# Four-head attention in six steps a quad, and a moved gate product in the first expert stage

**Trace summary.** The page is one execution under the profiler, slowest core; times in us unless marked ns, Lnnn a source line. Parts: engine busy times, 40 slices in busy tenths (PEclk is TensorE's granted clock), DMA queues, the critical chain, the costliest instruction groups (busy, mean ns, idle before and its releaser), DMA issues. The chain is left out here.

```text
span 4062.3 us, 64442 instructions
## 1 busy us (share of the span) xinstructions
PE 3582.5 (88%) x21036; PEld 1987.6 (49%) x21036; DVE 2103.2 (52%) x5202; ACT 2288.0 (56%) x6447; POOL 630.1 (16%) x885
## 2 busy tenths in 40 slices
PE   2479989999999998997999989998788888888998
PEld 1257633333333333664447743332577777774444
DVE  1357644444444443453447745554566666664444
ACT  0047644444454444665547756665577777774443
POOL 4621000000000000000331100000333333330000
PEclk7679999999999999998999989999899999999999
DMA  8810000000000000111000000000000000000000
GB/s 227 239 70 0 0 1 0 0 0 0 0 0 0 0 0 1 22 24 17 0 0 0 0 1 1 0 0 1 1 0 0 0 0 0 0 0 8 17 17 20
DMA packets 66595, 67.89 MB, mean 17 GB/s; under 512 B 47444, under 2 KB 62036, under 8 KB 66260
## 3 DMA queue, kind: packets, MB, share of 16 engines
q1 hardware_dynamic: 53078, 33.10, 3.4%
q0 software_dynamic: 6144, 20.98, 1.9%
q10 hardware_dynamic: 7296, 12.85, 1.2%
HBM read 54.32 MB, written 6.29 MB: 15 GB/s over the span
## 5 line engine op out<-in xcount | busy, mean ns | idle before, releaser
L1018 ACT ACTIVATE f_hid<-psum 128x384 f32<-128x384 f32 x1024 | 425.0, 492 | 391.1 <-PE psum L921 389.9
L1100 DVE TENSOR_TENSOR f_xg<-psum,f_xa 128x384 f32<-128x384 f32 x512 | 284.7, 556 | 463.2 <-PE psum L909 458.9
L935 PE MATMUL psum<-f_hid,weights_b_sbuf 128*64 128x384 f32 x2048 | 416.4, 485 | 0.0
L921 PE MATMUL psum<-f_xg,f_folded 64*128 64x384 f32 x2048 | 400.9, 510 | 0.0
L2481 POOL TENSOR_SCALAR a_query_b<-a_query,weights_c_sbuf 128x384 f32<-128x384 f32 x256 | 314.4, 1248 | 488.9 <-DVE a_query L2390 488.9
L2356 ACT ACTIVATE a_prob<-psum,a_peak 128x192 f32<-128x192 f32 x768 | 313.0, 447 | 13.4 <-DVE a_peak L2435 13.4
L2232 PE MATMUL psum<-a_key,a_query_b 128*128 128x192 f32 x1536 | 279.4, 332 | 6.5 <-issue 6.2
L2232 PEld LDWEIGHTS psum<-a_key,a_query_b 128*128 128x128 f32 x1536 | 252.9, 191 | 41.2 <-issue 24.5
L921 PEld LDWEIGHTS psum<-f_xg,f_folded 64*128 64x128 f32 x2048 | 176.7, 186 | 196.8 <-issue 128.6
L909 PE MATMUL psum<-f_parts_t,f_pick 96*64 96x384 bf16 x1024 | 180.9, 349 | 67.0 <-DVE f_xg L1100 57.4
L909 PEld LDWEIGHTS psum<-f_parts_t,f_pick 96*64 96x64 bf16 x1024 | 57.0, 106 | 360.6 <-DVE f_xg L1100 213.8
(11 more groups left out here) (292 smaller groups left out, 7170.6 us busy)
## 6 DMA issues: line engine op xcount, KB each, us to landing
emb_image<-images ACTq DMA_DIRECT2D x8, 1568.0 KB, 19.4
emb_image<-images SPq DMA_DIRECT2D x8, 1568.0 KB, 17.8
a_z<-a_o SPq DMA_DIRECT2D x256, 24.0 KB
weights_c_sbuf<-pack_c SPq DMA_DIRECT2D x1, 4512.5 KB, 13.5
out<-f_tokens SPq DMA_DIRECT2D x64, 64.0 KB, 1.7
weights_b_sbuf<-pack_b SPq DMA_DIRECT2D x1, 2498.5 KB, 12.8
emb_gathered<-neighbours,emb_index POOLq DMA_INDIRECT x128, 7.3
out<-f_tokens SPq DMA_DIRECT2D x64, 32.0 KB, 1.9
```

Source lines behind the costliest of these rows:

```text
L921: nc.tensor.matmul(chip.psum[:, 2 * (e % 2) + b, 0:QN], folded[half, e * F0:(e + 1) * F0], xg[half, e % ring, :], start=True, stop=True).t ...
L935: last = nc.tensor.matmul(chip.psum[64 * b:64 * b + 64, 4, 0:QN], op["f0_w2"][:, e * D:(e + 1) * D], hid[:, e % ring, b, :], start=False, ...
L1018: last = nc.scalar.activation(hid[:, e % ring, b, :], chip.psum[:, 2 * (e % 2) + b, 0:QN], ACT.Relu)
L1100: nc.vector.tensor_tensor(xg[:, e % ring, :], chip.psum[:, 5, 0:QN], xa[:, u, :], ALU.mult).then_inc(xg_ready[e], 1)
```

**Old kernel.**

| | us |
|---|---|
| time, median of 3 (lowest to highest) | 4060.48 (4060.22 to 4061.62) |
| time of the profiled execution | 4064.08 |
| its span | 4062.3 |
| TensorE matmul busy | 3582.5 (88%) |
| ScalarE busy | 2288.0 (56%) |
| VectorE busy | 2103.2 (52%) |
| TensorE weight loads busy | 1987.6 (49%) |
| GpSimd busy | 630.1 (16%) |
| from 3100 to 3200 us, in the four-head attention: TensorE / ScalarE / VectorE / GpSimd busy | 89.8 / 73.8 / 65.1 / 37.7 |

**Task.**

```python
def _L0_ffn_ref(x, gate_w, gate_b, w1, b1, w2, b2, gamma, beta):   # 16 experts, 2 per token
    topk_vals, topk_idx = jax.lax.top_k(x @ gate_w + gate_b, 2)
    topk_w = jax.nn.softmax(topk_vals, axis=-1)
    h = jax.nn.relu(jnp.einsum('bsh,ehf->bsef', x, w1) + b1)
    expert_out = jnp.einsum('bsef,efh->bseh', h, w2) + b2
    sel = jnp.take_along_axis(expert_out, topk_idx[:, :, :, None], axis=2)
    y = x + jnp.sum(topk_w[..., None] * sel, axis=2)
    return (y - mu(y)) / jnp.sqrt(var(y) + 1e-05) * gamma + beta
...
def _L3_attn_ref(x, Wq, bq, Wk, bk, Wv, bv, Wo, bo):               # 4 heads of 16, N = 192
    q, k, v = heads(x @ Wq.T + bq), heads(x @ Wk.T + bk), heads(x @ Wv.T + bv)
    attn = jax.nn.softmax(jnp.einsum('bhnd,bhmd->bhnm', q, k) * 16 ** -0.5, axis=-1)
    out = jnp.einsum('bhnm,bhmd->bhnd', attn, v).transpose(0, 2, 1, 3).reshape(B, N, C)
    return out.astype(jnp.bfloat16).astype(jnp.float32) @ Wo.T + bo
...
h = h + _L0_ffn_ref(_layernorm(h), ...)
h = h + _L3_attn_ref(_layernorm(h), ...)
```

**Patch.** In the first expert stage the second of a group's two gate products comes after both output products instead of between them; VectorE gates one more expert between the score gap and its wait for the exponential, and ScalarE takes that exponential half a group earlier. The four-head attention is rebuilt in six steps a quad: two heads for the last 64 queries of both sequence pairs (steps 0 and 1), then two heads for the first 128 queries of each pair (steps 2 to 5). GpSimd masks the keys by head instead of spreading the queries, and the queries are the weights that TensorE loads. Three sets of two PSUM banks take turns; in a step the scaling is one step behind the scores, the transposes two and the product with the values three. The pieces that the engines run in each step:

```diff
 
     nc.vector.tensor_tensor(w["gap"][:, :], w["best2"][:, :], w["best1"][:, :], ALU.subtract).then_inc(gap_ready, 1)
+    if between:
+        between()
     dve.wait_ge(ratio_ready, it + 1)
     step(nc.vector.tensor_scalar(w["whole"][:, :], w["ratio"][:, :], 1.0, None, ALU.add))
     wait()
...
                         output(1 - u, q - 1, E0 - 2)
-                    spread_ahead(u, q, 2 * g + 4, more)
                     if g:
                         output(u, q, 2 * g - 1)
                     elif not at_start(q):
                         output(1 - u, q - 1, E0 - 1)
+                    spread_ahead(u, q, 2 * g + 4, more)
                     if g == 0 and more:
                         norm.average(pe, 1 - u, q + 1)
                     if g == 1 and more:
...
                     if g == 2 and not at_start(q):
                         post.squares(act, 1 - u, q - 1)
-                    if g == 5 and more:
-                        exponentiate(q + 1)
                     if g == 6 and more:
                         keep_gates(1 - u, q + 1)
                     keep_hidden(q, 2 * g)
...
                         post.logs(act, 1 - u, q - 1)
                         post.powers(act, 1 - u, q - 1)
+                    if g == 4 and more:
+                        exponentiate(q + 1)
                     keep_hidden(q, 2 * g + 1)
 
             norm.squares(act, 0, 0)
...
             def values(u, q):
...
+                weight = op["a3_wv"].rearrange("p (b g r e) -> p r b g e", b=2, g=2, r=2)
+                for pair in range(2):
+                    at = pair * T
+                    for rows, k, first, tokens, r in ((slice(0, P), 0, 0, P, 0), (slice(0, P), 2, 64, P, 1),
+                                                      (slice(0, 64), 1, 128, 64, 0), (slice(64, P), 1, 0, 64, 1)):
+                        last = nc.tensor.matmul(spare[rows, (3 * pair + k) * 64:(3 * pair + k + 1) * 64],
+                                                xn[:, u, at + first:at + first + tokens], weight[:, r, :, :, :],
+                                                start=True, stop=True)
                 last.then_inc(value_done, 1)
...
+            def score(u, q, s):
+                phase, g = s // 2, s % 2
+                if s == 0:
+                    pe.wait_ge(key_m_ready, q + 1)
+                before = earlier(u, q, s, 3)
                 if before:
...
+                    pe.wait_ge(prob_act[before[2]], before[1] + 1)
                     pe.wait_ge(prob_dve[before[2]], before[1] + 1)
...
+                pe.sem_inc(pe_passed, 1)
+                for pair in ((0, 1) if phase == 0 else (phase - 1,)):
+                    at = pair * T
+                    for b in range(2):
+                        half = slice(64 * b, 64 * b + 64)
+                        keys_of = key_m[half, u, 2 * g:2 * g + 2, at:at + T]
+                        if phase:
+                            last = nc.tensor.matmul(bank(s, b), query[half, u, at:at + main], keys_of, start=True, stop=True)
+                        else:
+                            last = nc.tensor.matmul(bank(s, b)[64 * pair:64 * pair + 64, :], query[half, u, at + main:at + T],
+                                                    keys_of, start=True, stop=True)
+                last.then_inc(scored[s], 1)
...
             def turn(step):
                 if step is None:
                     return
...
+                u, q, s = step
+                pe.wait_ge(even_dve[s], q + 1)
+                pe.wait_ge(even_act[s], q + 1)
+                pe.wait_ge(even_pool[s], q + 1)
+                for b in range(2):
+                    for k in range(3):
+                        probs = even[:, s % 3, b, :, :].rearrange("p h t -> p (h t)")[:, k * P:(k + 1) * P]
+                        last = nc.tensor.transpose(bank(s, b)[:, k * P:(k + 1) * P], probs, ident)
+                last.then_inc(prob_done[s], 1)
...
             def mixing(step):
...
+                if step is None or step[2] < 2:
...
+                pair, g = s // 2 - 1, s % 2
+                pe.wait_ge(prob_act[s], q + 1)
+                pe.wait_ge(prob_dve[s], q + 1)
+                if s == 2:
                     pe.wait_ge(value_ready, q + 1)
...
+                for k in range(3):
+                    for b in range(2):
+                        last = nc.tensor.matmul(chip.psum[64 * b:64 * b + 64, 6, pair * T:(pair + 1) * T],
+                                                value[:, u, pair, k, b, 64 * g:64 * g + 64],
+                                                prob_t[:, g, b, k, pair, :], start=(g == 0 and k == 0),
+                                                stop=(g == 1 and k == 2), skip_group_check=True)
+                last.then_inc(mixed[s], 1)
...
             def quad(u, q, more, more2):
...
+                for s in range(count):
+                    score(u, q, s)
+                    if s == 0 and more:
                         if not (isinstance(q, int) and q < 2):
                             pe.wait_ge(h_ready, q - 1)
                         queries(1 - u, q + 1)
...
+                    if s == 1 and more:
+                        keys(1 - u, q + 1)
+                    if s == 2 and more:
+                        values(1 - u, q + 1)
+                    if s == 3 and more2:
                         pe.wait_ge(value_ready, q + 2)
                         centre(q + 2)
...
+                    if s == 4 and more2:
+                        average(q + 2)
+                    if s == 5 and not at_start(q):
                         if more2:
                             pe.wait_ge(log_ready, q + 3)
+                        elif more:
+                            pe.wait_ge(value_ready, q + 2)
+                        else:
+                            pe.wait_ge(h_ready, q - 1)
                         leave(q - 1)
...
+                    turn(earlier(u, q, s, 2))
...
+            def keep_keys(q):
                 act.wait_ge(key_done, q + 1)
...
+                if not at_start(q):
+                    act.wait_ge(key_m_ready, q)
+                nc.scalar.activation(key[:, :], spare[:, 0:QN], ACT.Identity, bias=op["a3_bk"]).then_inc(key_ready, 1)
...
+            def keep_even(step):
+                if step is None:
+                    return
+                u, q, s = step
+                act.wait_ge(inverse_ready[s], q + 1)
+                nc.scalar.activation(even[:, s % 3, 1, 1, :], prob[:, s % 3, 1, 1, :], ACT.Copy,
+                                     scale=inverse[:, s % 3, 1, 1:2]).then_inc(even_act[s], 1)
...
             def quad(u, q, more, more2):
...
+                for s in range(count):
+                    keep_turned(earlier(u, q, s, 2))
+                    act.wait_ge(peak_ready[s], q + 1)
+                    for b in range(2):
+                        for h in range(2):
+                            last = nc.scalar.activation(prob[:, s % 3, b, h, :], bank(s, b)[:, h * T:(h + 1) * T], ACT.Exp,
+                                                        bias=peak[:, s % 3, b, h:h + 1],
+                                                        accum_out=total[:, s % 3, b, h:h + 1])
+                    last.then_inc(exp_ready[s], 1)
+                    keep_even(earlier(u, q, s, 1))
+                    if s == 1 and more:
+                        keep_keys(q + 1)
+                    if s == 2 and not at_start(q):
+                        round_mix(q - 1)
+                    if s == 3 and more2:
                         keep_centre(q + 2)
...
+                    if s == 4 and more2:
                         deviation(q + 2)
...
             def keep_turned(step):
                 if step is None:
                     return
...
+                u, q, s = step
+                phase, g = s // 2, s % 2
+                dve.wait_ge(prob_done[s], q + 1)
+                if not at_start(q):
+                    dve.wait_ge(mixed[s + 4 if s < 2 else s], q)
+                if phase:
+                    out = prob_t[:, g, 1, :, phase - 1, 0:main]
+                    turned = bank(s, 1).rearrange("p (k t) -> p k t", k=3)
+                else:
+                    out = prob_t[:, g, 1, :, :, main:T]
+                    turned = bank(s, 1).rearrange("p (k g t) -> p k g t", k=3, g=2)
+                nc.vector.tensor_copy(out, turned).then_inc(prob_dve[s], 1)
...
+            def make_even(step):
+                if step is None:
+                    return
+                u, q, s = step
+                dve.wait_ge(exp_ready[s], q + 1)
+                nc.vector.reciprocal(inverse[:, s % 3, :, :], total[:, s % 3, :, :]).then_inc(inverse_ready[s], 1)
+                dve.wait_ge(inverse_ready[s], q + 1)
+                for h in range(2):
+                    last = nc.vector.tensor_scalar(even[:, s % 3, 0, h, :], prob[:, s % 3, 0, h, :],
+                                                   inverse[:, s % 3, 0, h:h + 1], None, ALU.mult)
```

(186 more changed lines are left out.)

115 lines of the change are left out of this document (42 added, 73 removed).

**Effect.** Slower: a run takes 0.64% more time than it did.

The changed kernel takes 4086.75 us (median of 7 runs, 4072.33 to 4093.5), the kernel before 4060.22 us (4058.27 to 4063.52). The ratio is 1.0064, with a 95% interval of 1.0049 to 1.0079: slower by about 26 us. Two large moves stand behind this small one.

A forecast was written before the change was run, and what follows sets the result against it. It took TensorE to bound the first expert stage and the chain of exponentials, scaling, transposes and copies to bound the attention. 4060 - 60 + 35 = 4035 us, between 3975 and 4085, with 0.62 for faster.

The forecast's parts named there:

- 60 us off the first expert stage: First expert stage: moved gate product and earlier exponential remove TensorE's idle time, 60 us off, bounds 40 to 75.
- 35 us on the four-head attention: Four-head attention: six steps take 26.5 us a quad with slack against 25.4 before, so 32 quads cost about 35 us more.
- the price of the matmuls behind the waits: Attention steps: six transposes at 0.13, 0.8 us in all, and the average at 2 x 0.46.
- these three waits: Attention, three steps a quad: values cost about 2.1 us more, average 1.8, output projection 1.4, waiting for ScalarE's last pass.
- The chain without the clock: Attention: transposes, ScalarE's copy, exponentials and scaling take about 3.4 us a step with hand-overs, 20.4 a quad before extras.
- the saved score and value products bring nothing: Attention: fewer matmuls and copies gain nothing, as each head's chain of exponentials, scaling, transposes and copies binds, not TensorE.
- time that the modelled ends of matmuls hide: First expert stage: steadier issue of matmuls also frees time beyond the visible idle time; no separate size given.
- The wait for the gates' chain: First expert stage: some gain comes back as the gates' chain ends nearer to the transposition of the gates; no size given.
- the 57.4 us in which TensorE waits for VectorE's gating: First expert stage: 57.4 of 67.0 us idle before the gate product, blamed on only one output product between two gate products.
- The strongest way to the other side: Attention steps 0 and 1: small score products run two by two, hand-overs cost 0.1 more; quad 28 us, kernel about 4083; slower had 0.26.

**Why the prediction was wrong.**

It forecast 4035 us, faster, between 3975 and 4085, as 60 us off the first expert stage and 35 us on the four-head attention. Measured were 4086.75 us, slower by a ratio of 1.0064 (1.0049 to 1.0079).

**The main cause: the rebuilt attention lets TensorE stand still at three places in a quad, and behind most of these pauses its granted clock falls to half.** In the changed kernel the clock over the attention is 0.86, and it was 1.00 before. With the pauses filled by idle products (matmuls whose results nothing reads), and every wait as long as it was, the clock was 0.99, the stage 837 instead of 934 us, and the kernel took 3986.66 us, ratio 0.9821 (0.9805 to 0.9838) to the kernel before. So the half clock costs 0.0243 of 4060 us, about 99 us. Without it the change would have been faster.

**The step that failed** is the price of the matmuls behind the waits. Three small projections stand ahead of a step's transposes and wait for ScalarE: the values for the keys, the average for the centred squares, the output projection for the logarithm. The prediction found these three waits and set down what each holds up, but took the transposes at 0.8 us and the average's product at 0.9 us from rows at full clock, and put the cost of a lower clock at nothing: it never asked whether TensorE would stay at full clock with a pause of 1.0 to 1.6 us ahead of them. In a quad of the trace where the clock falls behind all three, they take 1.46 to 1.54 us and 1.65 us, and value products of 1.2 us take 1.9 to 2.2 us, while the granted clock goes down to 0.50. These products lie on the same chain as the waits, so the loss adds to the wait instead of hiding under it. The Trainium skill, page "TensorE: Matmul & The Clock Gate", section "A second HAM failure mode: psum-queue depth-cycling", tells of a kernel where short idle spells between groups of matmuls made the clock go to and fro between half and full; this trace agrees, with 0.50 behind pauses of 1.03, 1.56 and 1.39 us, which here are waits for ScalarE and not, as there, a cycling through PSUM banks.

**The chain without the clock was sized rightly.** The prediction gave the six steps 26.5 us a quad against 25.4 before, 35 us in all. With the pauses filled the attention took 837 us, against 810 in a kernel with the old attention and the same expert stage: 27 us more. A quad took 26.4 us there (from one quad's third step at 3215.53 to the next one's at 3241.89), and its terms came out too: a step without a wait took 3.4 us, as forecast, and the steps with the values, the average and the output projection 2.2, 1.3 and 1.5 us more, where the prediction had 2.1, 1.8 and 1.4; the step that waits for VectorE's value copies took 0.7 more, where it had 0.4. The prediction's reason why the saved score and value products bring nothing, that the old order was already bound by the chain of exponentials, scaling, transposes and copies, was not tested by itself.

**The waits themselves are the other part.** With the values, the average and the output projection put behind the transposes and value products of their steps, and the same 4458 matmul records in the stage, the attention took 785 us at a clock of 0.98 and the kernel 3938.73 us, ratio 0.9696 (0.968 to 0.9712). So neither six steps nor masked keys make the attention slow; the place of three small projections does, by the waits it makes and the clock that falls behind them.

**The first expert stage was right in its mechanism and too small in size.** The prediction took 60 us off, with 40 to 75 as bounds. With this part alone the kernel took 3963.75 us, ratio 0.9771 (0.9755 to 0.9787), 96 us less than the 4059.37 us of the kernel before beside it. The prediction counted the idle time that the page shows (67.0 us before the gate product, 2.5 us after). It named time that the modelled ends of matmuls hide, but gave it no price: the output products, which now follow one another in twos, fell from 416.4 to 373.4 us busy for the same 2048 records, 43.0 us. The wait for the gates' chain that it foresaw grew by 12.9 us (13.4 to 26.3). Together, 64.5 + 43.0 - 12.9 = 94.6 us. It also read the idle time partly wrong: it put the 57.4 us in which TensorE waits for VectorE's gating down to the single output product between two gate products, but in the trace they are two waits a quad, 1.52 and 0.28 us, and 32 x 1.80 = 57.6. At the longer one VectorE itself stands still until ScalarE has made the exponential. A quad of this stage took 34.30 us before (781.76 to 816.06) and 31.28 after (787.11 to 818.39); of these 3.02 us, 1.72 lie in the group of experts that held the longer pause and the rest in the others. No run made the two halves of this part singly, the moved gate product and the earlier exponential.

**The strongest way to the other side was the wrong one.** The prediction let the attention get to 28 us a quad and the kernel to 4083 us by small score products running two by two. In the trace the four of a step take 0.81 us from start to start (3203.67 to 3204.48), no more than the two large ones (0.85, from 3225.28 to 3226.13 with the pauses filled). That 4083 lies close to the measured time is luck: the quad took 29.2 us (934 / 32), from the clock, and the expert stage gave back about 95 us where 60 were forecast.

What stays open is how much pause it takes. The pause of 1.03 us before the values is followed by slow transposes in 13 quads and by fast ones in 17, and the attention before has a pause of 1.04 us at a clock of 1.00:

```profile
3102.31 1.20 PE L2246 MATMUL psum<-weights_b_sbuf,a_even 128*128 128x128 f32 x9 [1.04 <-DVE a_even L2454]
```

So the length of a single pause doesn't decide.

**What to carry to other kernels.**

When a change makes TensorE wait more often, price the matmuls behind each wait at half clock as well, as the bad end of the range, and read the granted clock of the stage in the next trace before looking at anything else; pauses of 1.0 to 1.6 us at three places in a quad cost 99 us here through the clock. A small product that waits for the last pass of another engine belongs behind the products that others wait for, not ahead of them: that move alone was worth 3.7% (ratio 0.9696 against 1.0064). And where a change takes waits away, the idle time of the page need not be the whole gain: here 67.0 us of it went with a gain of about 95, because products that had stood apart came together.

**What was not expected of the hardware.**

Idle products sped the kernel up: 17 more matmuls a quad, which shorten no wait, took 99 us off by keeping the granted clock at 0.99. Four score products on 64 rows and 64 columns took as long (0.81 us) as two on 64 rows and 128 columns (0.85 us), so the four ran side by side. A stage with pauses of 0.79 to 0.95 us in its quads kept a clock of 0.98, while one with pauses of 1.03 to 1.56 us had 0.86. And the fall is not the same in each quad: behind the same three waits it came 63 times in 90.
